# Recurrent stage at a new block of tokens: the next keys scanned ahead of two mixes, an output norm put off by one step, and the attention's weights loaded in two parts

## The chip, the cores and the metric

The kernel runs on the 8 cores of one Trainium2 chip. Each core takes one of the 8 batch elements (2048 tokens of 1024 features) from start to end; the cores exchange nothing and share only the memory. The metric is the device time, in microseconds, of the slowest core. In the profile PE is TensorE (PEld its weight loads), DVE is VectorE, ACT is ScalarE, POOL is GpSimd and SP is SyncE, which here only issues DMAs; GpSimd issues DMAs too, those that cast from f32 to bf16.

## The reference

```python
# part 1, on x normalised (HIDDEN 1024, B 8, T 2048)
xk = x * time_mix_k + x_prev * (1.0 - time_mix_k)     # xv, xr alike
k = xk @ W_k.T;  v = xv @ W_v.T;  r = sigmoid(xr @ W_r.T)
# over t, per channel, with w = time_decay, u = time_first:
p = max(pp, u + k_t)
wkv_t = (exp(pp-p)*aa + exp(u+k_t-p)*v_t) / (exp(pp-p)*bb + exp(u+k_t-p) + 1e-9)
p2 = max(w + pp, k_t)
aa, bb, pp = exp(w+pp-p2)*aa + exp(k_t-p2)*v_t, exp(w+pp-p2)*bb + exp(k_t-p2), p2
x1 = x + layernorm((r * wkv) @ W_o.T)
# part 2, on y = layernorm(x1): two layers, each of
#   token shift, qkv, l2 norm, rotary, local attention (window 512, 8 heads of 64), wo, residual
#   token shift, layernorm, w1 (1024 to 2*2730), a * gelu(g), w2, residual
out = x1 + layernorm(part2(layernorm(x1)))
```

## The kernel before

The program of each engine is written out by hand: a function per engine calls small helpers in the order in which the engine is to work, and every helper waits on the semaphores of what it needs. Nothing reorders these calls, so the order within an engine's function is the order of the work around the change. There are three stages in a row: the recurrent part (`rwkv_*`, `front_g`, `front_y`), and then, for each of two layers, the attention (`attn_*`) and the gated network (`ffn_*`).

The recurrent stage holds channels in the partitions and time along the free axis. It goes over 4 blocks of 512 tokens, and in each block over 4 pairs of 128 output channels: `NPS` = 16 steps, `ps`, of which `ps` = 4, 8 and 12 begin a new block. One step does, for its pair:

- TensorE: V into `pr`, the transpose of a token tile, K of the next step into `pk`, R into `pr`, and the output product of token tile `ps - 5` into `po`.
- VectorE: `pp_v` scans the running maximum of the keys (`PP`), `dd_v` makes `DD`, `d12_v` two clamped differences `E1` and `DP`, `state_v` the scans `BB` and `AA` and the quotient's `QD`. Between them stand the closing products of the step before (`av_v`, `sv_v`, `nm_v`, `nq_v`, `wk_v`), the statistics of the token tile 6 ahead (`bn1_v`, `ag1_v`) and those of output tile g = `ps - 6` (`bn2_v`, `ag2_v` give m2) and its residual sum (`z_v`).
- ScalarE: `sg_s` a sigmoid of `DD`, `rstd1_s` the root r2 of tile g, `e_s` the two exponentials `E1` and `E2`, `vt_s` and `ht_s` copies out of PSUM, `h_s` the input norm of tile `ps + 6` (`HT`), `y0_s` the output norm of tile g (`ZJ` a sum of squares, r3 a root, then `X1T` and `Z`), `rq_s` a reciprocal by logarithm and exponential, `rg_s` a sigmoid of R. Sigmoid, and logarithm with exponential, have different tables; each change is a table load, that the profile lists at the line of the instruction that needs it.
- GpSimd: copies of one column each that carry the scans from block to block (`carry_g` before a scan, `carry2_g` after), the negated means that `h_s` and `y0_s` wait for (`n1_g`, `n3_g`, and `nz_g` for a difference of means), and the store of each normed tile as bf16 (`y16_g`).

In the last step of a block VectorE also makes `DX`, the difference of neighbouring tokens of the next block (`dx_v`), and the three mixes `XK`, `XV`, `XR` out of it: ScalarE scales `DX` by the mix weights, eight instructions a mix (`sc_s`), and VectorE adds `H` (`mix_v`). K of the new block needs the mix of `XK`, V that of `XV`, R that of `XR`.

Behind the steps the last output tiles, 10 to 15, are normed in a loop of their own. In step 15 GpSimd issues the loads of the attention's weights, `WQKV` (from L1755) and `WOF`; their SBUF lies where the recurrent stage's weights and mixes were. SP loads the rotary table `RT` behind the store of tile 11, and GpSimd multiplies it (`rt_g`, L1767) ahead of its operations for tile 14. The attention's first matmuls wait for `wa_in`; its first ScalarE instruction, `SQ` (L1443), comes behind the norm of tile 15. SP's loads of the token tiles (`xa_y` into `XA`, `xb_y` into `XB` for the residual) and its stores are one queue as well.

## Time and profile before

| | us |
|---|---|
| median of three runs (1881.05 to 1884.1) | 1883.37 |
| the profiled execution | 1881.12 |
| its span on the slowest core, core 0 | 1879.2 |
| spans of the other cores | 1868.2 to 1875.8 |
| busy on core 0: TensorE, VectorE, ScalarE, GpSimd | 1626.0, 1055.5, 868.7, 557.7 |

The span runs from the first to the last instruction of the core and the rest of the execution's time lies around it. The rows below give start and duration in microseconds, measured from the start of the span on core 0. A name such as `MV` stands for several small buffers. The steps before the change start (VectorE's first scan `PP`) at 121.60 for step 4, 212.88 for step 8 and 311.11 for step 12; the recurrent stage ends at about 439.

### The profile page before, as it was taken

The page shows a single profiled execution, that of the slowest core. Times are in us where ns is not written, and L with a number is a line of the kernel's source. Part 1 is how long each engine was busy: PE and PEld are TensorE (multiplying, and loading weights), DVE is VectorE, ACT ScalarE, POOL GpSimd, SP SyncE. Part 2 cuts the span into 40 slices and gives each one's busy share as a digit, 9 for nine tenths or more (in the row PEclk, how much of TensorE's full clock was granted, in tenths as well). Part 3 has the DMA queues.
Part 4 walks back from the last instruction along what each step waited for, and adds up shares of the span by engine and source line. Part 5 has one row for each costly group of instructions (what it writes and reads, how often), then busy time and mean ns, then how long its engine had stood idle before and what let it go on. Part 6 is the DMA issues. An engine that isn't in the chain of part 4 may idle for free.

```text
span 1879.2 us, 31982 instructions; the slowest of 8 cores (1868.2 to 1879.2 us)
## 1 busy us (share of the span) xinstructions
PE 1626.0 (87%) x9713; PEld 810.2 (43%) x9904; DVE 1055.5 (56%) x1688; ACT 868.7 (46%) x1591; POOL 557.7 (30%) x648
## 2 busy tenths in 40 slices
PE   2747575856999979999999998899979999999997
PEld 1323232322556544444444443456644444444443
DVE  6979787965788862423323224788982342424323
ACT  5787888754667752222222212667762222222220
POOL 2212121124978620110201003888711030210302
PEclk9889798987999999999999999999989999999999
DMA  9601131298699959420403146599969530211301
GB/s 194 112 15 53 57 100 46 90 197 196 107 160 179 168 158 194 104 79 8 149 1 107 40 81 146 114 168 179 159 169 196 105 107 18 90 67 34 113 1 68
DMA packets 163260, 203.35 MB, mean 108 GB/s; under 512 B 91666, under 2 KB 104466, under 8 KB 163092
## 3 DMA queue, kind: packets, MB, share of 16 engines
q1 hardware_dynamic: 129556, 141.94, 29.0%
q0 software_dynamic: 33536, 59.35, 20.6%
q8 instruction: 83, 1.36, 0.3%
q14 instruction: 85, 0.70, 0.1%
HBM read 176.70 MB, written 54.54 MB: 123 GB/s over the span
## 4 chain that ended last, share of the span: by engine, by line
PE 64%; ACT 10%; issue 10%; DVE 9%; DMA 3%; POOL 2%; SPq 1%; ACTq 0%; DVEq 0%; POOLq 0%
PE bg_l L734 16%; PE by_l L763 16%; PE ba_l L734 15%; PE psa_l L571 5%; PE psa_l L596 2%; PE psa_l L609 2%; DVE MX_l L1084 2%; PE psa_l L645 2%; PE pr L458 1%; PE psa_l L619 1%; ACT PRB_l L1476 1%; PE psa_l L600 1%; DMA RT_l<-rot 1%; ACT XR L1311 1%; DMA HQ_l<-y 1%
## 5 line engine op out<-in xcount | busy, mean ns | idle before, releaser
L1239 DVE SCALAR_TENSOR_TENSOR HACT_l<-ba_l,SMW,GE_l 128x512 bf16<-128x512 f32 x168 | 126.1, 751 | 420.7 <-PE ba_l L734 390.7
L734 PE MATMUL bg_l<-HB_l,W1G_l 128*128 128x512 bf16 x1381 | 331.1, 380 | 1.5
L1577 ACT ACTIVATE GE_l<-bg_l,SMW 128x512 bf16<-128x512 f32 (+1 forms) x176 | 120.9, 687 | 449.5 <-PE bg_l L734 415.9
L734 PE MATMUL ba_l<-HB_l,W1G_l 128*128 128x512 bf16 x1315 | 314.8, 379 | 1.5
L763 PE MATMUL by_l<-W2P_l,HACT_l 128*128 128x512 bf16 x1377 | 305.0, 379 | 1.6
L1877 POOL TENSOR_TENSOR YS_l<-YS_l,B2B_l 128x1024 f32<-128x1024 f32 x32 | 75.5, 2359 | 614.8 <-DMA YS_l<-yb 451.9
L571 PE MATMUL psa_l<-WQKV_l,HQ_l 128*128 128x512 bf16 x717 | 216.0, 394 | 28.4 <-DMA HQ_l<-y 18.8
L1476 ACT ACTIVATE PRB_l<-psa_l,MX_l 128x640 bf16<-128x640 f32 (+4 forms) x256 | 186.1, 728 | 56.9 <-DVE MX_l L1084 40.4
L734 PEld LDWEIGHTS bg_l<-HB_l,W1G_l 128*128 128x128 bf16 x1408 | 138.0, 98 | 167.4 <-issue 2.7
L1084 DVE TENSOR_REDUCE MX_l<-psa_l 128x1 f32<-128x640 f32 (+4 forms) x256 | 188.5, 737 | 36.1 <-PE psa_l L600 20.5
L763 PEld LDWEIGHTS by_l<-W2P_l,HACT_l 128*128 128x128 bf16 x1408 | 137.3, 98 | 163.3
L734 PEld LDWEIGHTS ba_l<-HB_l,W1G_l 128*128 128x128 bf16 x1344 | 131.5, 98 | 158.6
L1256 DVE TENSOR_TENSOR YS_l<-YS_l,by_l 128x512 f32<-128x512 f32 x64 | 44.0, 688 | 170.9 <-PE by_l L763 161.3
L1095 DVE COPY PTB_l<-psa_l 128x640 bf16<-128x640 bf16 (+4 forms) x256 | 114.6, 448 | 30.8 <-PE psa_l L609 23.3
L596 PE MATMUL psa_l<-KR_l,QZ_l 128*128 128x128 bf16 (+3 forms) x483 | 111.7, 288 | 11.1 <-ACT OS_l L1495 8.8
L609 PE MATMUL psa_l<-CBF,PRB_l 128*128 128x128 bf16 x1120 | 106.2, 221 | 14.3 <-ACT PRB_l L1476 10.0
L1495 ACT ACTIVATE OS_l<-psa_l 128x65 f32<-128x65 f32 x256 | 58.1, 227 | 85.4 <-PE psa_l L619 76.2
L458 PE MATMUL pr<-XR,WR 128*128 128x512 bf16 x251 | 69.0, 433 | 31.1 <-ACT VT L1320 30.7
L619 PEld LDWEIGHTS psa_l<-VR_l,PTB_l 128*128 128x128 bf16 x1120 | 65.7, 99 | 68.3 <-issue 22.0
L458 PE MATMUL pk<-XK,WK 128*128 128x512 bf16 x250 | 68.2, 430 | 21.9 <-DVE XK L859 21.5
L619 PE MATMUL psa_l<-VR_l,PTB_l 128*128 128x65 bf16 x1120 | 77.3, 195 | 11.3 <-DVE PTB_l L1095 4.8
L1600 POOL TENSOR_SCALAR MV<-MV 128x1 f32<-128x1 f32 x32 | 27.8, 870 | 199.3 <-ACT MV L1283 190.2
(172 smaller groups left out, 2353.9 us busy)
## 6 DMA issues: line engine op xcount, KB each, us to landing
W1G_l<-w1i POOLq DMA_DIRECT2D x10, 2048.0 KB, 23.5
YR_l<-ya SPq DMA_DIRECT2D x32, 512.0 KB, 5.3
yb<-YR_l SPq DMA_DIRECT2D x32, 512.0 KB, 5.7
YL_l<-yb SPq DMA_DIRECT2D x64, 256.0 KB, 5.1
YS_l<-yb SPq DMA_DIRECT2D x32, 512.0 KB, 3.3
W2P_l<-w2p POOLq DMA_DIRECT2D x10, 1024.0 KB, 47.1
ya<-YS_l SPq DMA_DIRECT2D x16, 512.0 KB, 3.0
out<-YS_l SPq DMA_DIRECT2D x16, 512.0 KB, 3.8
```

The lines of the kernel that those rows point to most:

```text
L458: i = pe.matmul(dst, W[:, kc, oc * 128:oc * 128 + 128], X[:, kc, :], start=(kc == 0), stop=(kc == CH - 1))
L571: i = pe.matmul(R.product("qkv"[w], n), R.HQ[:, n % 2, kc, :], R.WQKV[:, kc, 512 * w:512 * w + 512], start=(kc == 0), stop=(kc == CH - 1))
L596: i = pe.matmul(S[:, 128 * i0:128 * i1], R.QZ[:, n % 3, h, :], R.KR[:, h // 2, ch[i0][0]:ch[i0][0] + i1 - i0, :], start=True, stop=not masked)
L609: i = pe.transpose(R.turned(g)[:, kk * 128:kk * 128 + 128], R.PRB[:, g % 3, kk * 128:kk * 128 + 128], cbf("ident"))
L619: i = pe.matmul(R.ohead(g), R.PTB[:, g % 3, kk * 128:kk * 128 + 128], R.VR[:, ch[kk][0], g % 8, :], start=(kk == 0), stop=(kk == len(ch) - 1))
L734: i = pe.matmul(bank[:], R.W1G[j // 4][:, kc, s_ % 8 * 128: s_ % 8 * 128 + 128], R.HB[:, kc, :], start=(kc == 0), stop=(kc == CH - 1))
L763: i = pe.matmul(R.BY[half][:], R.HACT[:, j, tc * 128:tc * 128 + 128], R.W2P[:, j, half * 512:half * 512 + 512], start=(j == 0), stop=(j == ...
L1084: v.reduce_max(R.MX[:, g % 4:g % 4 + 1], R.score(g)[:, 0:128 * len(window(g // 8))], axis=AX.X, negate=True).then_inc(dve_done.sem, dve_do ...
L1095: v.tensor_copy(R.PTB[:, g % 3, 0:nk], R.turned(g)[:, 0:nk]).then_inc(dve_done.sem, dve_done.tick("pt", l, g))
L1239: v.scalar_tensor_tensor(R.HACT[pr, j, :], (R.BG if last else R.BA)[jp][pr, :], smw(f"b1i{l}")[pr, 2 * j:2 * j + 1], R.GE[pr, jp, :], ALU. ...
L1476: s.activation(R.PRB[:, g % 3, 0:nk], R.score(g)[:, 0:nk], AF.Exp, bias=R.MX[:, g % 4:g % 4 + 1]).then_inc(act_done.sem, act_done.tick("ex ...
L1577: s.activation(R.GE[po, jp, :], R.BG[jp][pi, :], AF.Gelu, bias=smw(f"b1i{l}")[pi, bc:bc + 1]).then_inc(act_done.sem, act_done.tick("gelu", ...
```

## The change

At a new block VectorE no longer makes all three mixes before the next step's scan: only `XK` stays where it was; the mix of `XV` goes behind `dd_v` of the new step, that of `XR` behind its `d12_v`. ScalarE does the input norm `h_s` ahead of `rq_s` in the last step of a block also, and the output norm of tile g of that step is put off to the next step, between `h_s` and `rq_s`; the norm that belongs to that next step goes behind `rq_s`. GpSimd's small operation and store for the tile that is put off move with it, and SP issues the token tile of the next step one step sooner. `WQKV` is loaded in two parts: chunks 0 to 4 at the end of step 14, once the last K product is done, and chunks 5 to 7 in step 15; `WOF` goes behind the store of tile 9. The attention waits for both parts.

```diff
@@ -657,7 +657,7 @@
                     wo_pe(pe, l, n, int(kind[2]), 2 * part, 2 * part + 2)
 
         def attn_pe(pe, l):
-            pe.wait_ge(wa_in[l], 16)
+            pe.wait_ge(wa_in[l], 16 if l else 32)
             for n in range(l, 3):
                 if l == 0 and n == 0:
                     pe.wait_ge(dve_done.sem, dve_done.at("z", NT - 2, 1))
@@ -987,9 +987,13 @@
                 if ps:
                     sv_v(v, ps - 1)
                 dd_v(v, ps)
+                if ps and ps % 4 == 0:
+                    mix_v(v, 1, ps // 4)
                 if ps:
                     nm_v(v, ps - 1)
                 d12_v(v, ps)
+                if ps and ps % 4 == 0:
+                    mix_v(v, 2, ps // 4)
                 if g >= 0:
                     bn2_v(v, g)
                 if ps:
@@ -1016,8 +1020,6 @@
                     if g >= 0:
                         z_v(v, g, 0)
                         z_v(v, g, 1)
-                    mix_v(v, 1, ps // 4 + 1)
-                    mix_v(v, 2, ps // 4 + 1)
             av_v(v, NPS - 1)
             bn2_v(v, 10)
             sv_v(v, NPS - 1)
@@ -1412,20 +1414,20 @@
                     ht_s(s, ps + 5)
                 if last:
                     sc_s(s, 0, ps // 4 + 1)
+                if ps + 6 < NT:
+                    h_s(s, ps + 6)
+                if p == 0 and g > 0:
+                    y0_s(s, g - 1)
+                    rq_s(s, ps)
+                    y0_s(s, g)
                 else:
-                    if ps + 6 < NT:
-                        h_s(s, ps + 6)
-                    if 0 <= g < NT:
+                    if not last and g >= 0:
                         y0_s(s, g)
-                rq_s(s, ps)
+                    rq_s(s, ps)
                 rg_s(s, ps)
                 if last:
                     sc_s(s, 1, ps // 4 + 1)
                     sc_s(s, 2, ps // 4 + 1)
-                    if ps + 6 < NT:
-                        h_s(s, ps + 6)
-                    if 0 <= g < NT:
-                        y0_s(s, g)
             for g in range(10, NT + 1):
                 if g < NT:
                     rstd1_s(s, MV2[:, g % 4, :], dve_done.at("m2", g), "r2", g)
@@ -1685,12 +1687,11 @@
             for ps in range(NPS):
                 q = ps - 6
                 carry_g(g, ps)
-                if q >= 1:
+                if q >= 1 and ps % 4:
                     y16_g(g, q - 1)
                 if ps == NPS - 1:
                     g.wait_ge(pe_done.sem, pe_done.at("v", NPS - 1, 1))
-                    g.wait_ge(dve_done.sem, dve_done.at("mix", 2, NF - 1))
-                    wa_g(g, 0)
+                    wa_g(g, 0, 5, CH)
                 if 0 <= q < NT:
                     negmean_g(g, MV2[:, q % 4, :], act_done.at("r2", q), "n2", q)
                     nz_g(g, q)
@@ -1703,11 +1704,19 @@
                                   ).then_inc(pool_done.sem, pool_done.tick("hc", b))
                 if ps + 6 < NT:
                     n1_g(g, ps + 6)
-                if 0 <= q < NT:
+                if q >= 1 and ps % 4 == 0:
+                    n3_g(g, q - 1)
+                    y16_g(g, q - 1)
+                if q >= 0 and (ps % 4 < 3 or ps + 1 == NPS):
                     n3_g(g, q)
                 carry2_g(g, ps)
+                if ps == NPS - 2:
+                    g.wait_ge(pe_done.sem, pe_done.at("k", NPS - 1, 1))
+                    wa_g(g, 0, 0, 5)
             g.wait_ge(dve_done.sem, dve_done.at("nm", NPS - 1))
             y16_g(g, 9)
+            g.wait_ge(dve_done.sem, dve_done.at("mix", 2, NF - 1))
+            wof_g(g, 0)
             qz_g(g, 0)
             v1_g(g, 0)
             for q in range(10, NT + 1):
@@ -1752,11 +1761,10 @@
             g.dma_start(out=A[l].WOF[:], in_=wof_h[l].rearrange("(kc p) o -> p kc o", p=128)
                         ).then_inc(wof_in[l], 16)
 
-        def wa_g(g, l):
-            g.dma_start(out=A[l].WQKV[:], in_=wqkv_h[l].rearrange("(c p) o -> p c o", p=128)
+        def wa_g(g, l, c0=0, c1=CH):
+            g.dma_start(out=A[l].WQKV[:, c0:c1, :],
+                        in_=wqkv_h[l].rearrange("(c p) o -> p c o", p=128)[:, c0:c1, :]
                         ).then_inc(wa_in[l], 16)
-            if l == 0:
-                wof_g(g, 0)
 
         def rt_g(g, l, fb):
             R = A[l]
@@ -1938,8 +1946,10 @@
                         ).then_inc(zero_out, 16)
             for ps in range(NPS + 6):
                 g = ps - 6
-                if ps + 6 < NT:
+                if ps + 6 < NT and (ps % 4 or ps == 0):
                     xa_y(y, ps + 6)
+                if ps + 7 < NT and ps % 4 == 3:
+                    xa_y(y, ps + 7)
                 if ps == NPS + 2:
                     y.wait_ge(dve_done.sem, dve_done.at("wk", NPS - 1))
                     y.wait_ge(pool_done.sem, pool_done.at("bo", NPS - 1))
```

ScalarE, from the last instructions of step 7 into step 8 (`MV1` belongs to the input norm, `MV3` to the output norm, `MV2` to r2). Before:

```order
L1329 ACTIVATE RG<-pr 128x512 x2
L1311 ACTIVATE XV<-DX,TM 128x512 x8
L1311 ACTIVATE XR<-DX,TM 128x512 x8
L1280 ACTIVATE MV1<-MV1,SMW 128x1
L1283 ACTIVATE MV1<-MV1 128x1
L1291 ACTIVATE HT<-XA,MV1 128x1024
L1366 ACTIVATE ZJ,MV3<-Z,MV3 128x1024
L1370 ACTIVATE MV3<-MV3,SMW 128x1
L1374 ACTIVATE MV3<-MV3 128x1
L1379 ACTIVATE X1T<-Z,MV2 128x1024
L1384 ACTIVATE Z<-Z,MV3 128x1024
L1337 ACTIVATE SG<-DD,NU 128x512 x2
```

With the change:

```order
L1313 ACTIVATE XK<-DX,TM 128x512 x8
L1282 ACTIVATE MV1<-MV1,SMW 128x1
L1285 ACTIVATE MV1<-MV1 128x1
L1293 ACTIVATE HT<-XA,MV1 128x1024
L1355 ACTIVATE QD<-QD,SMW 128x1024
L1360 ACTIVATE RQ<-QD 128x1024
L1331 ACTIVATE RG<-pr 128x512 x2
L1313 ACTIVATE XV<-DX,TM 128x512 x8
L1313 ACTIVATE XR<-DX,TM 128x512 x8
L1339 ACTIVATE SG<-DD,NU 128x512 x2
L1282 ACTIVATE MV2<-MV2,SMW 128x1
```

The input norm now stands behind the scaling of XK, SG follows the scaling of XR, and the output norm of tile 1 (ZJ to Z) is gone from here. Further on in step 8 ScalarE has, with the change:

```order
L1386 ACTIVATE Z<-Z,MV3 128x1024
L1355 ACTIVATE QD<-QD,SMW 128x1024
L1360 ACTIVATE RQ<-QD 128x1024
L1368 ACTIVATE ZJ,MV3<-Z,MV3 128x1024
L1372 ACTIVATE MV3<-MV3,SMW 128x1
L1376 ACTIVATE MV3<-MV3 128x1
L1381 ACTIVATE X1T<-Z,MV2 128x1024
L1386 ACTIVATE Z<-Z,MV3 128x1024
L1331 ACTIVATE RG<-pr 128x512 x2
```

The first row is the end of tile 1's norm; RQ follows it, then the norm of tile 2, and only then RG. In the order before, RG followed RQ, and the norm of tile 2 stood ahead of both.

VectorE, from the end of step 7's residual sum into step 8. Before:

```order
L817 SCALAR_TENSOR_TENSOR Z<-po,MV2,XB 128x512 x2
L859 TENSOR_TENSOR XV<-XV,H 128x2048 x2
L859 TENSOR_TENSOR XR<-XR,H 128x2048 x2
L869 SCALAR_TENSOR_TENSOR PP<-SMW,CPP,pk 128x512
L951 TENSOR_TENSOR UN<-AA,VT 128x1024
L869 SCALAR_TENSOR_TENSOR PP<-SMW,CPP,pk 128x512
L956 TENSOR_TENSOR UN<-UN,SG 128x1024
L880 TENSOR_TENSOR DD<-PP,pk 128x1024
L961 TENSOR_TENSOR UN<-UN,VT 128x1024
L892 TENSOR_SCALAR E1<-DD,SMW 128x512 x2
L897 TENSOR_SCALAR DP<-DD,SMW 128x512 x2
```

With the change:

```order
L817 SCALAR_TENSOR_TENSOR Z<-po,MV2,XB 128x512 x2
L869 SCALAR_TENSOR_TENSOR PP<-SMW,CPP,pk 128x512
L951 TENSOR_TENSOR UN<-AA,VT 128x1024
L869 SCALAR_TENSOR_TENSOR PP<-SMW,CPP,pk 128x512
L956 TENSOR_TENSOR UN<-UN,SG 128x1024
L880 TENSOR_TENSOR DD<-PP,pk 128x1024
L859 TENSOR_TENSOR XV<-XV,H 128x2048 x2
L961 TENSOR_TENSOR UN<-UN,VT 128x1024
L892 TENSOR_SCALAR E1<-DD,SMW 128x512 x2
L897 TENSOR_SCALAR DP<-DD,SMW 128x512 x2
L859 TENSOR_TENSOR XR<-XR,H 128x2048 x2
```

Both scans and DD passed the two mixes; the mix of XV stands behind DD, that of XR behind DP, and the statistics of the output tile (BN_STATS, next row) behind that.

GpSimd, from the carries into step 15. Before:

```order
L1648 COPY CAA<-AA 128x2
L1628 COPY PP<-CPP 128x2
L1632 COPY CPP<-PP 128x2
L1636 COPY BB<-CBB 128x2
L1638 COPY AA<-CAA 128x2
L1727 DMA y_0<-Z 128x1024
L1756 DMA WQKV_l<-wqkv 128x8x1536
L1752 DMA WOF_l<-wof 128x4x1024
L1600 TENSOR_SCALAR MV<-MV 128x1
```

With the change:

```order
L1647 COPY CBB<-BB 128x2
L1650 COPY CAA<-AA 128x2
L1765 DMA WQKV_l<-wqkv 128x5x1536
L1630 COPY PP<-CPP 128x2
L1634 COPY CPP<-PP 128x2
L1638 COPY BB<-CBB 128x2
L1640 COPY AA<-CAA 128x2
L1736 DMA y_0<-Z 128x1024
L1765 DMA WQKV_l<-wqkv 128x3x1536
```

The first five chunks of WQKV went ahead of the carries of step 15 and of the store of tile 8 (`y_0<-Z`); the last three stand where the whole did, and WOF is gone from here to behind the next store.

## Rows read from the trace of the kernel before

**Rows 1.** The page: its first line, and the engines' shares of its chain.
```profile
span 1879.2 us, 31982 instructions; the slowest of 8 cores (1868.2 to 1879.2 us)
...
PE 64%; ACT 10%; issue 10%; DVE 9%; DMA 3%; POOL 2%; SPq 1%; ACTq 0%; DVEq 0%; POOLq 0%
```

**Rows 2.** Timeline of VectorE at step 4: start, duration, instruction [idle before, releaser].
```profile
114.42 2.36 DVE L859 TENSOR_TENSOR XV<-XV,H 128x2048 bf16<-128x2048 bf16 x2 [5.93 <-ACT XV L1311]
119.32 2.36 DVE L859 TENSOR_TENSOR XR<-XR,H 128x2048 bf16<-128x2048 bf16 x2 [2.53 <-ACT XR L1311]
...
128.46 0.68 DVE L904 TENSOR_TENSOR UN<-UN,RQ 128x1024 bf16<-128x1024 bf16 x1
...
131.24 0.21 DVE L783 BATCH_NORM_AGGREGATE MV<-BS 128x2 f32<-128x12 f32 x1
132.55 2.46 DVE L923 TENSOR_TENSOR_SCAN BB<-E,CBB 128x512 bf16<-128x512 f32 x2 [1.10 <-ACT E L1348]
```

**Rows 3.** Timeline of ScalarE at step 4.
```profile
99.80 5.00 ACT L1311 ACTIVATE XK<-DX,TM 128x512 bf16<-128x512 bf16 x8
...
109.33 5.00 ACT L1311 ACTIVATE XV<-DX,TM 128x512 bf16<-128x512 bf16 x8
...
119.24 1.28 ACT L1280 ACT_TABLE_LOAD   x1
```

**Rows 4.** Timeline of GpSimd, two negated means.
```profile
121.29 0.52 POOL L1600 TENSOR_SCALAR MV<-MV 128x1 f32<-128x1 f32 x1 [29.45 <-ACT MV L1283]
...
135.78 2.13 POOL L1600 TENSOR_SCALAR MV<-MV 128x1 f32<-128x1 f32 x1 [10.26 <-ACT MV L1283]
```

**Rows 5.** Timeline of ScalarE from step 7 to step 9.
```profile
195.98 1.14 ACT L1353 ACTIVATE QD<-QD,SMW 128x1024 f32<-128x1024 f32 x1
...
214.39 1.13 ACT L1366 ACTIVATE ZJ<-Z,MV 128x1024 bf16<-128x1024 f32 x1
...
217.43 1.24 ACT L1384 ACTIVATE Z<-Z,MV 128x1024 f32<-128x1024 f32 x1
...
226.59 1.06 ACT L1320 ACTIVATE VT<-pr 128x512 bf16<-128x512 f32 x2
...
242.75 1.33 ACT L1337 ACTIVATE SG<-DD,NU 128x512 bf16<-128x512 f32 x2
```

**Rows 6.** Timelines of ScalarE and VectorE at steps 12 and 13.
```profile
308.63 1.14 ACT L1366 ACTIVATE ZJ<-Z,MV 128x1024 bf16<-128x1024 f32 x1
...
324.00 2.46 DVE L923 TENSOR_TENSOR_SCAN BB<-E,CBB 128x512 bf16<-128x512 f32 x2 [0.35 <-ACT E L1348]
...
334.00 1.21 DVE L880 TENSOR_TENSOR DD<-PP,pk 128x1024 f32<-128x1024 f32 x1
```

**Rows 7.** Timelines of GpSimd, VectorE and ScalarE at the stage's end.
```profile
369.34 0.19 POOL L1648 COPY CAA<-AA 128x2 bf16<-128x2 bf16 x1 [2.46 <-DVE AA L944]
...
376.46 0.90 POOL L1756 DMA_DIRECT2D WQKV_l<-wqkv  x1 [2.84 <-DVE DP L897]
...
398.20 0.73 DVE L817 SCALAR_TENSOR_TENSOR Z<-pk,MV,XB 128x512 f32<-128x512 f32 x1
...
426.01 2.33 POOL L1767 TENSOR_TENSOR RT_l<-RT_l,QKS_l 128x1024 f32<-128x1024 f32 x1 [11.89 <-DMA RT_l<-rot]
...
438.91 0.58 ACT L1443 ACTIVATE SQ_l<-psa_l 128x512 f32<-128x512 f32 x1
```

**Rows 8.** DMA: WQKV's landing (KB, us); GpSimd's queue at 408.65:416.7; RT's landings.
```profile
WQKV_l<-wqkv POOLq DMA_DIRECT2D x1, 3072.0 KB, 29.1
...
q0 software_dynamic: 448, 0.87, 60.8%
...
DMA to landing us min/median/max: 4.1/8.1/18.1
```

**Rows 9.** The two gated networks: us, each engine's busy time (instructions), PEclk, DMA, GB/s.
```profile
700.00:1150.00 450.00, 447.74 (x2115) 206.95 (x2157) 121.47 (x167) 93.04 (x154) 52.86 (x38) 1.00 0.39 91
...
1420.00:1879.00 459.00, 446.79 (x2109) 206.22 (x2150) 156.61 (x232) 101.88 (x186) 71.16 (x32) 0.99 0.29 79
```

## The prediction

> **What bounds the kernel now.** The page says that TensorE's line holds 64% of the chain that ended last [rows 1]; that is the attention and the gated network, from about 440 us on, which the change does not touch. So I read the first stage by itself, in the timelines of VectorE, ScalarE and GpSimd from 95 to 445 us. It has 16 steps, and at steps 4, 8 and 12 a new block of 512 tokens begins. There VectorE stops twice: at step 4 it sits 5.93 us before the mix of XV and 2.53 us before that of XR, both times for ScalarE [rows 2], whose queue holds eight scalings for each mix, 5.00 us a set, and then two more table loads [rows 3]. Only behind these mixes does VectorE scan the new keys, although TensorE has had them for long. So a new block is a walk along ScalarE: what counts is when it can give E2, for which the scan BB waits, and VT.
>
> At the end of the stage the wait is another. GpSimd stands 11.89 us for the rotary table RT, with the block norm's small operations queued behind it, and ScalarE stands for those; from the table's landing at 426.0 it is 12.9 us to the first square of the attention at 438.91 [rows 7]. The table is late because the DMA engines are full: the load of WQKV takes 29.1 us, and while RT is in flight GpSimd's queue holds 60.8% of the engines' time; at its quickest such a table lands in 4.1 us [rows 8].
>
> **The change, part by part.** All edits of code order cost no instruction. I walk each boundary from the end of the scaling of XK.
>
> *Step 4.* Before: XK ends at 104.8. Now the norm of the token tile ahead (HT) comes next: two small operations, 0.6 us; GpSimd's negated mean; HT, 1.15 us. The mean is a 128x1 operation that took 0.52 us once and 2.13 us under VectorE's scans [rows 4]; here it falls under a scan too, so I take both as ends, and a middle of 1.5. HT then ends at 107.3 to 108.9. From the start of XK's set to that of XV's it was 9.53 us (99.80 to 109.33), 4.9 of them the set itself, since the instructions overlap a little; so RQ, a table load and RG take 4.63 [rows 3]. Now XV starts at 111.9 to 113.5, XR ends 9.8 later, at 121.7 to 123.3. Next is SG, with the sigmoid table still loaded since RG, so two loads of 1.28 us are gone. VectorE has by then scanned the keys and made DD, so SG needs nothing: SG 1.35, table 1.29, E1 and E2 1.95, E2 ends at 126.3 to 127.9. VectorE meanwhile has the mix of XR, 2.3, and what lay from 128.46 to 131.45, two products and a tile's statistics, 3.0; of it nothing waits on ScalarE, and it is ready at 126.9 to 128.4. BB started at 132.55 [rows 2]; it now starts 4.15 to 5.65 us sooner. **Middle 4.9 us.**
>
> *Step 8.* Here ScalarE was also full behind the boundary: from XK's end at 195.98 to SG of step 9 at 242.75 it idled little [rows 5]. The same walk gives XR ended at 213.0 to 214.6 and SG at 214.35 to 215.95; the second statistics of the old block (bn2) now come behind the mix of XR on VectorE, and 2.1 us behind its end, so m2 is at 217.5 to 219.1, and VT starts at 221.3 to 222.9 where it was 226.59: 3.7 to 5.3 us ahead. Then the bill: the output norm of tile 1, which stood behind XR from 214.39 to 218.67, is now in step 8, 4.2 us, and step 8 has its own too. From VT to the next SG it was 16.16 us; now 20.3. SG of step 9 comes at 241.6 to 243.2. Behind it DD of step 9 waits for the carry on GpSimd, which waits for r3 of tile 2, now behind RQ; and the x tile of step 9 is issued behind the store of tile 2, where the statistics already waited for it. I take 1.0 to the bad and 0.6 to the good. **Middle -0.2 us:** the gain of this boundary is only put off and paid back. What is late next is SG of step 9, on ScalarE.
>
> *Step 12.* No token tile is ahead here, and VectorE was the bound behind it. Sigmoid scalings end at 308.63 [rows 6]; SG ends at 309.96, the mix of XR at 311.05, m2 at 313.1, table and root to 315.0, E2 at 316.95, BB at 317.1 where it was 324.00 [rows 6]: 6.9 us. Of this the order RQ, norm of tile 6, RG gives some back: r3 of tile 6 comes at 326.3, GpSimd's carries take 1 to 2 us more, and DD of step 13 starts at 327.4 to 328.4 where it was 334.00 [rows 6]. **5.6 to 6.6, middle 6.1 us.**
>
> *The loads.* WQKV was issued at 376.46. Five eighths now go behind the carries of step 14, at 369.5 (the carry of AA, at 369.34, is their last) [rows 7], 6.9 us ahead of the old issue, the rest at the old place, WOF 20 us later behind the store of tile 9. The queue had its first traffic about 3 us behind the issue and was then never empty, so its end comes up to 6.9 us sooner. While RT is in flight, from 408.65 to 416.7, GpSimd's queue took 0.608 x 8.05 = 4.9 us of the engines [rows 8]; nearly all of it was WOF, and the store of tile 9 behind WOF is another 1.7. So RT lands 6.6 us sooner, less 0.8 for one more DMA issue on GpSimd ahead of n2 of tile 10, which starts the chain up to RT's own issue. **5.8 us.** Ends: -0.8 (the engines are limited by what all eight cores draw, and the relief is eaten), and 9, where the second XB tile's wait takes over (its chain stands 8 us under RT's).
> The extra wait on WQKV (32 for 16) costs nothing: it had landed at 405.6, 22 us before TensorE's first use. The early part stands ahead of the store of y16 tile 8, for which z of tile 10 waits; that z ran at 398.20 [rows 7]: 5/8 of 29.1 us is 18, so the store lands by about 390 and is covered by 8 us; were it not covered, the loss would be what it lands later than 398.
>
> *Sum.* 4.9 - 0.2 + 6.1 + 5.8 = 16.6 us. Behind the stage every core runs its own stream, so this moves the end one for one. The profiled execution took 1881.12 us (span 1879.2); less 16.6 it is 1864.5. The median of the runs was 1883.37, 2.25 above it, so I forecast **1866.8 us**.
>
> Two rules weighed. Row: GpSimd's 128x1 operation takes 0.52 or 2.13 us [rows 4]. The Trainium skill, SBUF — State Buffer, section Who interferes with whom, says that a VectorE operation with two inputs in SBUF and a GpSimd operation that reads SBUF exclude each other for the whole instruction. By that rule the mean at 105.45 waits for the scan that ends at 106.25, which makes HT start at about 106.9, inside my ends; the sum would be 17 instead of 16.6.
> Row: GpSimd's queue held 60.8% against about half for SP's while both were loaded [rows 8]. The Trainium skill, DMA: Bandwidth & Descriptors, section Queues, rings and completion order, says that each engine goes round its queues, a packet at a time, so neither starves. By that rule in even turns WOF's going frees 4.0 us, not 4.9, and the sum is 15.7.
>
> **The rivals.**
> *A: only the boundaries pay.* RT stays as late as it was, because all eight cores pull together and the traffic is merely reshuffled; for it: in the same stretch the engines were full; against: WOF's share is plain. 4.9 - 0.2 + 6.1 - 0.8 = 10.0, so 1873.4 us.
> *B: ScalarE holds every boundary.* The norm put off is paid back at step 12 as at step 8, and the deferred carry holds step 13. For it: step 8's walk; against: from step 12 on it is VectorE's operations for which ScalarE stands idle, and DD started 10.0 us behind BB with no gap. Step 12 then gives 2.6 (the two table loads) and the sum is 4.9 - 0.2 + 2.6 + 5.8 = 13.1, so 1870.3 us. With A as well it is 1876.9.
> *C: more at the end.* RT's landing falls near its quickest and the XB tiles too: 9 and the upper ends, 5.65 + 0.6 + 6.6 + 9 = 21.9, so 1861.5 us.
> *D: slower.* TensorE's granted clock falls in the two gated networks: there it is 1.00 and 0.99 over 450 and 459 us [rows 9]. Each 0.01 is worth 9 us, so from 0.023 lower it eats 16.6 us and 3.8 more. Against it: no instruction of those stages changes its place. 1888 us if it comes.
> *E: no change.* The cores meet at a later limit, such as a weight load of the attention that is paced by the memory, and the first stage's gain becomes a wait. For it: the weight loads of the networks are issued in the attentions by all cores at once; against: TensorE is busy 447.74 of 450 us in the first network [rows 9], so nothing there was late. 1883 us.
>
> **How the numbers follow.** Forecast (all of the sum within 3 us) 0.48, A 0.15, B 0.15, C 0.12, D 0.04, E 0.06. The range must hold the forecast, A, most of B and most of C: 1860.5 to 1875.5 us. A measurement of this kernel tells some 0.2%, 3.8 us: faster 0.90, same 0.06, slower 0.04.
>
> **What would show it.** VectorE's scan PP of steps 4, 8 and 12 stands ahead of the mixes of XV and XR; no table load between XR and SG; BB of step 4 about 4.9 us sooner from the start of the stage; at step 9 a new wait of VectorE, DD for GpSimd's PP, of 5 to 7 us; step 12's BB, counted from XK's last scaling, 6.9 us sooner; GpSimd's wait for RT near 6 us instead of 11.9, and the first square of the attention near 422. I am wrong if that square comes later than 430, if step 9 is more than 1 us behind, or if the square is early and the end is not.

## The result, and the profile after

| | before | with the change |
|---|---|---|
| median of 18 runs, us | 1883.32 | 1877.8 |
| ratio, 95% interval | | 0.9952, 0.9939 to 0.9965 |
| profiled execution, us (span) | 1881.12 (1879.2) | 1875.05 (1873.2) |
| mean span of the eight cores | 1873.9 | 1865.2 |
| first square of the attention, mean over the cores | 437.1 | 428.5 |

The kernel is faster by 9.0 us (6.6 to 11.5), a time of about 1874; in six of the 18 runs cores of one die ran slower, which the ratio leaves out and the median of 1877.8 does not. The forecast was 16.6 us, and the end of its range 1875.5.

The page of the change (slowest core 3) and its cores (span, granted clock):

```profile
span 1873.2 us, 32169 instructions; the slowest of 8 cores (1858.5 to 1873.2 us)
...
PE 69%; ACT 10%; issue 8%; DVE 8%; DMA 3%; POOL 1%; SPq 1%; ACTq 0%; DVEq 0%; POOLq 0%
```

```profile
core 0: 1858.5 us, clock 0.953
...
core 2: 1869.1 us, clock 0.937
core 3: 1873.2 us, clock 0.939
core 4: 1860.4 us, clock 0.962
```

Core 0, on which the prediction was worked out, is 20.7 us shorter and is now the quickest; cores 2 and 3 have a lower clock and set the time. So one core against itself misleads here, and I use means over the eight cores below. The rows are of core 0, as ahead of the prediction.

Step 4, VectorE, with the change (answers to [rows 2]):

```profile
103.79 2.45 DVE L944 TENSOR_TENSOR_SCAN AA<-E,CAA,UN 128x512 bf16<-128x512 f32 x2
106.16 2.34 DVE L859 TENSOR_TENSOR XK<-XK,H 128x2048 bf16<-128x2048 bf16 x2
112.56 1.28 DVE L869 TENSOR_TENSOR_SCAN PP<-SMW,CPP,pk 128x512 f32<-128x512 f32 x1 [4.07 <-PE pk L458]
...
116.87 1.22 DVE L880 TENSOR_TENSOR DD<-PP,pk 128x1024 f32<-128x1024 f32 x1
119.56 2.36 DVE L859 TENSOR_TENSOR XV<-XV,H 128x2048 bf16<-128x2048 bf16 x2 [1.47 <-ACT XV L1313]
...
124.46 2.36 DVE L859 TENSOR_TENSOR XR<-XR,H 128x2048 bf16<-128x2048 bf16 x2 [0.35 <-ACT XR L1313]
...
129.69 2.46 DVE L923 TENSOR_TENSOR_SCAN BB<-E,CBB 128x512 bf16<-128x512 f32 x2
```

ScalarE and GpSimd there ([rows 3, 4]):

```profile
108.69 1.24 ACT L1293 ACTIVATE HT<-XA,MV 128x1024 bf16<-128x1024 f32 x1 [3.02 <-POOL CBB L1647]
...
114.46 5.00 ACT L1313 ACTIVATE XV<-DX,TM 128x512 bf16<-128x512 bf16 x8
...
124.26 1.32 ACT L1339 ACTIVATE SG<-DD,NU 128x512 bf16<-128x512 f32 x2
```

```profile
105.84 2.70 POOL L1602 TENSOR_SCALAR MV<-MV 128x1 f32<-128x1 f32 x1 [14.02 <-ACT MV L1285]
```

The order is as foretold: keys scanned and DD made ahead of the two mixes, SG right behind the scaling of XR with no table load, BB bound by VectorE's own work. But BB is 2.86 us sooner, not 4.9: ScalarE stands 3.02 us for the negated mean, which lasts until XK's mix is over. (The row of HT names the copy of CBB, GpSimd's next operation; what HT waits for in its code is the mean.)

Steps 9 and 12, VectorE (DD of step 9, its token tile, and four rows of steps 12 and 13; [rows 5, 6]):

```profile
236.46 1.22 DVE L880 TENSOR_TENSOR DD<-PP,pk 128x1024 f32<-128x1024 f32 x1 [5.88 <-POOL PP L1630]
...
243.10 1.29 DVE L778 BATCH_NORM_STATS2 BS<-XA 128x6 f32<-128x512 f32 x2 [0.64 <-DMA XA<-x]
...
298.59 1.28 DVE L869 TENSOR_TENSOR_SCAN PP<-SMW,CPP,pk 128x512 f32<-128x512 f32 x1 [1.44 <-PE pk L458]
...
307.93 2.35 DVE L859 TENSOR_TENSOR XR<-XR,H 128x2048 bf16<-128x2048 bf16 x2
...
316.23 2.46 DVE L923 TENSOR_TENSOR_SCAN BB<-E,CBB 128x512 bf16<-128x512 f32 x2 [0.35 <-ACT E L1350]
...
326.71 1.22 DVE L880 TENSOR_TENSOR DD<-PP,pk 128x1024 f32<-128x1024 f32 x1 [0.41 <-POOL PP L1630]
```

ScalarE at the same places:

```profile
240.15 1.33 ACT L1339 ACTIVATE SG<-DD,NU 128x512 bf16<-128x512 f32 x2
...
307.04 1.32 ACT L1339 ACTIVATE SG<-DD,NU 128x512 bf16<-128x512 f32 x2
...
425.12 0.58 ACT L1445 ACTIVATE SQ_l<-psa_l 128x512 f32<-128x512 f32 x1
```

GpSimd at the stage's end ([rows 7]), and below it the DMA queues from 403 to 412.2, while RT is in flight (packets, MB, share; [rows 8]):

```profile
389.25 0.77 POOL L1761 DMA_DIRECT2D WOF_l<-wof  x1
...
412.22 2.33 POOL L1775 TENSOR_TENSOR RT_l<-RT_l,QKS_l 128x1024 f32<-128x1024 f32 x1 [6.83 <-DMA RT_l<-rot]
```

```profile
q1 hardware_dynamic: 1570, 1.86, 90.0%
q0 software_dynamic: 218, 0.40, 31.4%
```

Before, in the window of [rows 8], SyncE's queue had:

```profile
q1 hardware_dynamic: 444, 1.34, 45.9%
```

GpSimd's queue gave way, from 60.8% to 31.4%; SyncE's own transfers took its place, from 45.9% (the prediction's "about half", in no row it shows) to 90.0%.

### The profile page after: what moved, and what is told of

Same layout as the page of the kernel before. It is cut to its first block, busy times and chain, and to the rows that moved or that the text cites. A ratio compares the mean times of both kernels' runs of the same rounds, so it can differ in the third digit from the quotient of the medians.

```text
span 1873.2 us, 32169 instructions; the slowest of 8 cores (1858.5 to 1873.2 us)
## 1 busy us (share of the span) xinstructions
PE 1674.0 (89%) x9904; PEld 817.7 (44%) x9904; DVE 1054.9 (56%) x1688; ACT 862.4 (46%) x1585; POOL 562.3 (30%) x649
## 3 DMA queue, kind: packets, MB, share of 16 engines
q0 software_dynamic: 33552, 59.35, 20.7%
## 4 chain that ended last, share of the span: by engine, by line
PE 69%; ACT 10%; issue 8%; DVE 8%; DMA 3%; POOL 1%; SPq 1%; ACTq 0%; DVEq 0%; POOLq 0%
PE bg_l L734 16%; PE by_l L763 16%; PE ba_l L734 15%; PE psa_l L571 6%; PE psa_l L596 3%; PE psa_l L609 2%; PE psa_l L645 2%; PE pr L458 2%; PE pk L458 2%; DVE MX_l L1086 2%; DMA HQ_l<-y 1%; PE psa_l L619 1%; ACT PRB_l L1478 1%; PE psa_l L600 1%; PE po L473 1%
## 5 line engine op out<-in xcount | busy, mean ns | idle before, releaser
L734 PE MATMUL bg_l<-HB_l,W1G_l 128*128 128x512 bf16 x1408 | 334.9, 381 | 0.0
L571 PE MATMUL psa_l<-WQKV_l,HQ_l 128*128 128x512 bf16 x768 | 234.5, 405 | 21.3 <-DMA HQ_l<-y 14.1
L596 PE MATMUL psa_l<-KR_l,QZ_l 128*128 128x512 bf16 (+3 forms) x496 | 115.8, 291 | 12.6 <-ACT OS_l L1497 11.3
L458 PE MATMUL pr<-XV,WV 128*128 128x512 bf16 x256 | 69.6, 434 | 30.3 <-ACT RG L1331 16.8
L458 PE MATMUL pk<-XK,WK 128*128 128x512 bf16 x256 | 77.2, 469 | 21.0 <-DVE XK L859 21.0
L596 PEld LDWEIGHTS psa_l<-KR_l,QZ_l 128*128 128x128 bf16 x496 | 46.4, 98 | 91.2 <-issue 67.1
```

The source lines that it names most:

```text
L458: i = pe.matmul(dst, W[:, kc, oc * 128:oc * 128 + 128], X[:, kc, :], start=(kc == 0), stop=(kc == CH - 1))
L571: i = pe.matmul(R.product("qkv"[w], n), R.HQ[:, n % 2, kc, :], R.WQKV[:, kc, 512 * w:512 * w + 512], start=(kc == 0), stop=(kc == CH - 1))
L596: i = pe.matmul(S[:, 128 * i0:128 * i1], R.QZ[:, n % 3, h, :], R.KR[:, h // 2, ch[i0][0]:ch[i0][0] + i1 - i0, :], start=True, stop=not masked)
L734: i = pe.matmul(bank[:], R.W1G[j // 4][:, kc, s_ % 8 * 128: s_ % 8 * 128 + 128], R.HB[:, kc, :], start=(kc == 0), stop=(kc == CH - 1))
```

## Where the microseconds came, and how much an execution moves them

This table is made from the rows of all eight cores: how much sooner than before DD of a step starts, and the first square SQ, both counted from DD of step 3 (untouched by the change); then the measured gain of the time, (1 - ratio) x 1882, with its interval. The change was profiled twice. A difference of the table smaller than that between its two rows is not shown by one profile.

| us sooner than before | DD 5 | DD 9 | DD 11 | DD 13 | DD 15 | SQ | time |
|---|---|---|---|---|---|---|---|
| forecast, summed | 4.9 | 4.7 | 4.7 | 10.8 | 10.8 | 16.6 | 16.6 |
| the change | 3.0 | 0.5 | 1.3 | 5.6 | 5.3 | 8.7 | 9.0 (6.6 to 11.5) |
| the change again | 3.0 | 1.3 | 2.5 | 7.5 | 7.2 | 10.7 | 9.4 (6.2 to 12.8) |
| boundaries only | 3.0 | 2.1 | 2.8 | 8.0 | 7.7 | 5.6 | 6.6 (4.1 to 9.2) |
| loads only | 0.0 | 0.1 | 0.3 | 0.3 | 0.3 | 2.9 | 2.8 (1.1 to 4.7) |
| table behind norm | 3.0 | 1.5 | 2.4 | 8.0 | 7.7 | 12.9 | 10.9 (7.5 to 14.1) |
| root first | 5.4 | 6.3 | 7.5 | 13.7 | 13.4 | 16.0 | 14.7 (12.0 to 17.1) |
| tile sooner | 3.0 | 1.9 | 3.7 | 9.4 | 9.0 | 12.5 | 10.5 (7.0 to 13.9) |
| norm kept | 2.9 | 4.3 | 4.7 | 7.8 | 7.5 | 10.5 | 8.8 (5.5 to 12.2) |
| WOF last | 3.0 | 0.8 | 1.6 | 7.3 | 7.0 | 12.6 | 5.8 (3.4 to 8.1) |
| all three | 5.5 | 5.8 | 6.8 | 12.8 | 12.5 | 23.1 | 18.6 (14.1 to 23.1) |
| carry first | 3.0 | 5.0 | 2.7 | 8.7 | 8.3 | 11.4 | 11.3 (8.8 to 13.7) |
| put off at 12 only | 3.0 | 4.2 | 4.6 | 10.7 | 10.6 | 14.2 | 13.2 (10.7 to 15.8) |
| best | 5.6 | 8.9 | 8.8 | 15.4 | 15.2 | 26.0 | 23.5 (19.9 to 27.3) |

## The experiments

Each is the kernel with the change and one edit, but for the two parts by themselves.

**Boundaries only, loads only.** The first takes the hunks of the loads back (`wa_in` at 16, one `wa_g` and `wof_g` in step 15 behind the last mix); the second has them alone on the kernel before.

> The change at the three block boundaries alone; the attention's weights are loaded as before, in one piece with WOF behind it. In the trace of the change the scan DD of step 15 starts 5.3 us sooner than before as a mean over the eight cores, where the prediction had 10.8. Theory 1 (the terms of the sum were too big, and what the stage gains reaches the end one for one): DD of step 15 again about 5.3 us sooner, the first square of the attention 4.5 to 6 us sooner, and the time 5.3 us below before, about 1878. Theory 2 (the boundaries are worth what the prediction said, and a later stage gives it back): the first square 9 to 11 us sooner and the end only 5. Theory 3 (the early loads are what disturbs the boundaries' gain): the time 8 to 11 us below before.

> The order at the boundaries as before; only WQKV in two parts and WOF behind the store of tile 9. Theory 1: DD of step 15 within 0.5 us of before, the first square 3.4 us sooner as a mean over the cores (it gained 8.7 with the change, 5.3 of them already there at step 15), the time about 1880. The prediction's own size is 5.8 us, about 1877.5. Rival: the relief is eaten by the other cores' traffic, the first square within 1 us of before and the time 1883; then the 3.4 us belong to the boundaries.

Ratios 0.9965 (0.9951 to 0.9978) and 0.9985 (0.9975 to 0.9994): 6.6 and 2.8 us, together 9.4 where the change has 9.0 and 9.4. Theory 1 stands for both: the terms were too big and add up; nothing behind the stage takes 7 us (from the first square to the end it is 1435.8 us with the boundaries alone, 1436.8 before). In detail it is less even. With the boundaries alone DD of step 15 is 7.7 us sooner and the first square only 5.6: the loads, no longer early enough, give 2.1 back. On core 0 of that kernel GpSimd stood 14.40 us for RT, more than before the change:

```profile
420.77 2.33 POOL L1772 TENSOR_TENSOR RT_l<-RT_l,QKS_l 128x1024 f32<-128x1024 f32 x1 [14.40 <-DMA RT_l<-rot]
```

**The table's multiplication behind the norm.**

```diff
-                if q == NT - 2:
-                    rt_g(g, 0, 0)
...
                     n3_g(g, q - 1)
+                if q == NT:
+                    rt_g(g, 0, 0)
```

> The change, and GpSimd's multiplication of the rotary table put behind its last operation for tile 15, so that the norm of tiles 14 and 15 no longer stands behind the landing of RT. Theory (the wait for RT is what ends the recurrent stage, 6.8 to 9.6 us on the cores of the changed kernel): the wait ahead of the negated mean of tile 14 goes, and the first square comes 5 to 8 us sooner, held next by the transposed loads HQ, for which TensorE waits until 420.6 on core 3, its first products 3 us behind; the time 5 to 8 us below the change, about 1868. Rival (the stage's end is set by the loads of HQ and WQKV, or by the rotary multiplication when the attention needs it): the first square comes sooner by less than 2 us, or it does and the end does not.

Ratio 0.9942 (0.9925 to 0.996): 1.5 to 1.9 us under the change, inside the intervals, so at the end not shown. The wait for RT is gone, but the first square is only 2.2 us sooner than with the change again (4.2 than in the change's first profile), not 5 to 8: as the rival had it, behind that wait stands the second gate, TensorE waiting for the transposed loads (core 3):

```profile
419.02 6.33 PE L571 MATMUL psa_l<-WQKV_l,HQ_l 128*128 128x512 bf16 x20 [9.28 <-DMA HQ_l<-y]
```

**The root ahead of the scaling of XK.**

```diff
                 if last:
+                    if ps + 6 < NT:
+                        rstd1_s(s, MV1[:, ps + 6, :], dve_done.at("m1", ps + 6),
+                                "r1", ps + 6)
                     sc_s(s, 0, ps // 4 + 1)
                 if ps + 6 < NT:
-                    h_s(s, ps + 6)
+                    h_s(s, ps + 6, not last)
```

> The change, and in the last step of a block the two small operations for the root r1 of the input norm ahead of the scaling of XK, so that GpSimd has its negated mean done by the end of the scaling. In the trace of the change ScalarE stands 3.41 us at step 4 and 2.18 us at step 8 for that mean, which took 3.09 and 1.86 us under VectorE's scan AA and the mix of XK (the prediction had 1.5 for it). Theory 1 (that wait is what step 4 lacked): BB of step 4 2.7 to 3.4 us sooner than with the change, so 6 us sooner than before; of it and of the 1.5 us at step 8 some part is lost in step 9, where VectorE waits for the token tile and for TensorE; the time 2 to 4 us below the change. Rival (VectorE bounds the boundary now, and the wait only moves): BB of step 4 less than 1 us sooner and no gain at the end.

Ratio 0.9922 (0.9909 to 0.9936). GpSimd's mean on core 0, then ScalarE's HT:

```profile
100.80 0.50 POOL L1606 TENSOR_SCALAR MV<-MV 128x1 f32<-128x1 f32 x1 [8.71 <-ACT MV L1285]
```

```profile
105.48 1.22 ACT L1294 ACTIVATE HT<-XA,MV 128x1024 bf16<-128x1024 f32 x1
```

The wait is gone (HT at 105.48 for 108.69). DD of step 5 is 2.4 us sooner than with the change and, against what I wrote, nothing of step 8's part is lost: DD of step 9 is 5.0 sooner than with the change again, since the same mean stood in step 7. The time is 5.3 to 5.7 us below the change: more than the 2 to 4 expected, and the most that any single edit gave. It isn't the size of the prediction's error, as the edit takes the whole mean out of the way, of which the prediction had counted 1.5 us at each of the two boundaries.

**The token tiles 11 and 15 a step sooner.**

```diff
-                if ps + 6 < NT and (ps % 4 or ps == 0):
+                if ps + 6 < NT and (ps % 4 > 1 or ps < 2):
                     xa_y(y, ps + 6)
-                if ps + 7 < NT and ps % 4 == 3:
+                if ps + 7 < NT and ps and ps % 4 in (0, 3):
                     xa_y(y, ps + 7)
```

> The change, and SyncE issues the token tiles 11 and 15 one step sooner too, in steps 4 and 8 ahead of the stores of that step. With the change VectorE stands 0.64 to 2.03 us (mean 1.30 over the cores) at step 9 for XA of tile 15, where before it stood 0.38 to 0.80 on three cores and not at all on five. Theory (that wait is a part of what step 8 pays back): it goes, BB of step 9 comes about 1 us sooner, and the end 0.5 to 1.2 us sooner. Rival (ScalarE holds step 9 anyway): the wait goes and DD of step 11 does not move by more than 0.3 us.

Ratio 0.9944 (0.9926 to 0.9963). The wait at step 9 is gone on all cores, BB of step 9 starts at 244.8 as a mean for 246.8 and 246.3 with the change, and the table has DD of step 11 1.2 us sooner than with the change again. The time, 1.1 to 1.5 us less, is inside the intervals.

This run also shows what holds step 9. Where the scan BB waits for ScalarE's E2, it starts 0.17 us behind E2's end, on all cores before the change and here. With the change it starts 0.18 to 1.43 us behind E2 (mean 0.72), without an idle moment of VectorE: on five cores it was VectorE's own work behind the late tile that came last. BB of step 9 on core 0, here and then with the change:

```profile
244.31 2.46 DVE L923 TENSOR_TENSOR_SCAN BB<-E,CBB 128x512 bf16<-128x512 f32 x2 [0.28 <-ACT E L1350]
```

```profile
245.82 2.46 DVE L923 TENSOR_TENSOR_SCAN BB<-E,CBB 128x512 bf16<-128x512 f32 x2
```

**The norm kept in its own step.** ScalarE and GpSimd:

```diff
-                if p == 0 and g > 0:
-                    y0_s(s, g - 1)
-                    rq_s(s, ps)
-                    y0_s(s, g)
-                else:
-                    if not last and g >= 0:
-                        y0_s(s, g)
-                    rq_s(s, ps)
+                if not last and g >= 0:
+                    y0_s(s, g)
+                rq_s(s, ps)
                 rg_s(s, ps)
                 if last:
                     sc_s(s, 1, ps // 4 + 1)
                     sc_s(s, 2, ps // 4 + 1)
+                    if g >= 0:
+                        y0_s(s, g)
...
                 carry_g(g, ps)
-                if q >= 1 and ps % 4:
+                if q >= 1 and ps % 4 == 0:
+                    n3_g(g, q - 1)
+                if q >= 1:
                     y16_g(g, q - 1)
```

> The change without the put-off output norm: tiles 1 and 5 are normed in steps 7 and 11 again, behind the scaling of XR (GpSimd's small operation for them behind the carries, so that DD does not wait for it); the input norm stays ahead of RQ, the scans ahead of the mixes. The prediction's view: at step 8 the norm put off is paid back in full, so DD of step 9 comes within 1 us of the change, while at step 12, where VectorE set the pace behind the boundary, putting it off was most of the gain, so without it the end is 3 to 4 us later than with the change. Rival 1 (the norm put off costs more than it gives, through the carry behind it on GpSimd, for which DD of step 9 waited 5.9 us): DD of step 9 is 2 us or more sooner than with the change, and the end not later. Rival 2 (putting it off is most of the gain everywhere): 6 us or more later.

Ratio 0.9953 (0.9935 to 0.9971): the same time. The prediction's view misses on both of its numbers. Rival 1 has both right (DD of step 9 more than 2 us sooner, the end not later), but not its reason: the carry costs little, as the run "the carries ahead of n3" shows below. Against the change again it is 3.0 us ahead at DD 9, and by DD 13 level: putting tile 1's norm off costs about 3 us at step 8, putting tile 5's off gives nearly 2 back from DD 11 to DD 13, and the two nearly cancel.

**WOF behind RT.** `wof_g(g, 0)` moves from behind `y16_g(g, 9)` to behind `rt_g(g, 0, 0)`.

> The change, and WOF is issued behind the multiplication of RT, some 25 us later than with the change, so that no weight load of GpSimd's queue is in flight with RT at all. The prediction had 4.9 us for WOF's going and measured together with the split 3.4. Theory (RT lands late because of what GpSimd's queue moves): RT lands 2 to 4 us sooner than with the change, the first square 2 to 3 us sooner, the end as well. Rival (the last loads are limited by the stores, the transposed loads and what all the cores draw): RT within 1 us of the change. WOF itself must not be late: the first product with it comes some 30 us behind the first square.

Ratio 0.9969 (0.9957 to 0.9982), 3 us above the change by the middles of intervals that overlap, though the first square is 2 us sooner than with the change again. RT came 46.0 us behind DD of step 15 where it was 49.1 and 49.0: the theory's first half. But the end does not follow, because TensorE stands a second time, for the third transposed load (core 3, both stands):

```profile
413.00 13.38 PE L571 MATMUL psa_l<-WQKV_l,HQ_l 128*128 128x512 bf16 x48 [11.92 <-DMA HQ_l<-y]
438.27 2.29 PE L571 MATMUL psa_l<-WQKV_l,HQ_l 128*128 128x512 bf16 x5 [11.89 <-DMA HQ_l<-y]
```

With the change the same core had them at

```profile
420.61 14.94 PE L571 MATMUL psa_l<-WQKV_l,HQ_l 128*128 128x512 bf16 x48 [9.91 <-DMA HQ_l<-y]
437.48 2.79 PE L571 MATMUL psa_l<-WQKV_l,HQ_l 128*128 128x512 bf16 x10 [1.94 <-DMA HQ_l<-y]
```

7.6 us of lead at the first are gone at the second. That WOF, now in flight, delays this load is not shown: in the next run WOF is long there, and TensorE stands 7.2 to 11.4 us for the same load. Nor does it account for the 3 us more of time: the mean span of this profiled execution, 1864.7, is that of the change (1865.2), and its cores 4 and 5 had a clock of 0.94.

**Root first, table behind the norm, HQ ahead of the tables.** SyncE's two `hq_y` go ahead of `tables_y`, with the edits of "the root ahead of the scaling of XK" and "the table's multiplication behind the norm".

> The change with the root r1 ahead of the scaling of XK, the table's multiplication behind the norm of tile 15, and the transposed loads HQ of the first two tiles ahead of the tables in SyncE's queue. With the table's multiplication put back alone, the wait for RT went and TensorE stood 9 to 16 us for HQ (until 419 to 423) instead. Theory (two gates stand 2 to 4 us apart at the stage's end, RT and HQ, and each hides the other's removal): with both gone the first square follows the norm of tile 15, 4 to 6 us sooner than with the root alone (421.5 as a mean), and the time 4 to 6 us below that kernel, about 1863. Rival (the data come no sooner whatever the order, as the DMA engines are full): less than 2 us.

Ratio 0.9901 (0.9877 to 0.9925). The first square, at 413.9, is 7.6 us sooner than with the root alone (7.1 by the table, which counts from step 3), more than expected, and follows the norm of tile 15 without a gap; the time is 3.9 us lower, just under what I expected. HQ ahead of the tables was not run by itself. The rest goes to the third transposed load, for which TensorE stood 9.45 us until 424.41 on core 0:

```profile
424.41 1.87 PE L571 MATMUL psa_l<-WQKV_l,HQ_l 128*128 128x512 bf16 x4 [9.45 <-DMA HQ_l<-y]
```

**The change again.** No edit.

> The change itself, beside the three kernels of this call. Theory (the gain is 5.5 to 7.5 us at the boundaries and 2.5 to 3.5 of the loads, and nothing behind the stage gives it back): ratio to the kernel before between 0.994 and 0.9965; DD of step 15 5.3 to 7.6 us sooner as a mean over the cores, the first square 8 to 10 us sooner, and the mean span less the mean time of the first square again 1436 to 1438 us, as it was before, with the change and in five of its variants. Rival (a later stage gives some back): that difference 3 us or more above the 1436.8 of before.

Ratio 0.995 (0.9932 to 0.9967). Mean span less mean first square: 1436.8 before, 1436.8 with the change, 1436.0 here, 1435.8 and 1436.7 with each part alone. The first square was 10.7 us sooner where I had 8 to 10.

**The carries ahead of n3.** At steps 8 and 12 `n3_g(g, q)` moves behind the next step's `carry_g`.

> The change, and at steps 8 and 12 GpSimd's carries into the next step ahead of its small operation for the norm of the same step's tile (n3 of tiles 2 and 6), so that DD of steps 9 and 13 no longer waits behind r3. Theory (the prediction's: what is late in step 9 is SG on ScalarE, the wait of DD beside it costs nothing or a few tenths): DD of step 9 5 to 6 us sooner, SG of step 9 sooner by less than 0.5, DD of step 11 and the end within 1 us of the change. Rival (the carry is what step 8 pays back): DD of step 11 and the end 2 us or more sooner.

Ratio 0.994 (0.9927 to 0.9953). DD of step 9 is 3.7 us sooner, not 5 to 6, as the store of tile 1 (behind Z) stands ahead of the carry as well; SG of step 9 is 0.8 us sooner, DD of step 11 0.3, DD of step 13 1.2; the time's middle is 1.9 us under the change run beside it, inside the intervals. This run alone does not settle who holds step 9, as the token tile took over: VectorE stood 2.55 us for it as a mean (1.32 with the change again). The run "the token tiles a step sooner" shows more: there DD of step 9 still waits 5.88 us for the carry, and BB waits for E2 on all eight cores. So the wait for the carry is beside ScalarE's path, as the prediction had it.

**Put off at step 12 only.** `if p == 0 and g > 0` becomes `if ps == 12`, tile 1 is normed in step 7, GpSimd's calls follow.

> The change, with the output norm of tile 1 left in step 7 (behind the scaling of XR) and only that of tile 5 put off to step 12. With no norm put off, from DD of step 8 to DD of step 9 it was 30.3 us and from DD of step 12 to DD of step 13 27.5; with both put off 32.4 and 24.4: it costs about 2 to 3 us at step 8 and gives about 3 at step 12, and the two kernels were equally fast. Theory: the two add, and this kernel has the better of both: DD of step 9 about 233, DD of step 13 3 us sooner than with the change, and the end 2 to 3 us below the change. Rival (what is saved in step 8 is lost again in steps 9 to 11, where VectorE waits for TensorE and the token tile): DD of step 13 and the end within 1 us of the change.

Ratio 0.993 (0.9916 to 0.9943): 3.8 us below the change run beside it, by the middles of intervals that overlap a little. DD of step 13 is 3.2 us sooner than with the change again. The two add, as the theory said.

**Best.** All that helped, together, as listed in the expectation.

> All that helped, together: the root r1 ahead of the scaling of XK, the norm put off at step 12 only, GpSimd's carries of step 13 ahead of n3 of tile 6, the token tiles 11 and 15 a step sooner, HQ ahead of the tables, the table's multiplication behind the norm of tile 15. From the kernel with the first, fifth and last of these (ratio 0.9901) less 1 us for the tiles and 2 to 3 us for the norm: about 1859, ratio 0.987 to 0.989, first square at 409 to 411. Rival (the attention takes no more: from the first square at 413.9 to the end that kernel needed 3.6 us more than the 1436.8 of before): the first square comes sooner, but the time stays at 1862 or above.

Ratio 0.9875 (0.9855 to 0.9894), 23.5 us below before, faster than both kernels. The first square is at 411.0, mean span less first square 1438.1.

## Why the prediction came out as it did

**The side and the main mechanism were right; the size was not, and in each term a step missed.** 16.6 us were forecast, 9.0 and 9.4 measured. The time from the ratio, about 1874, is inside the range by 1 us, and that is owed to the range's width, not to the sum; the median of all 18 runs, 1877.8, is outside. Rival A's 1873.4 is nearer in number than the forecast, but not by its mechanism: the loads did pay. No rival had the true one, that every term came out lower: step 4 gave 3.0 us in both profiles (4.9 forecast), step 8 took 1.7 and 0.5 away (0.2 forecast), step 12 gave 4.3 and 5.0 (6.1), and the loads 3.4 and 3.5 (5.8).

- **"it now starts 4.15 to 5.65 us sooner" (step 4): missed, 3.0.** The step that failed is the price of the negated mean, "both as ends, and a middle of 1.5": it took 2.70 us on core 0 and 2.7 to 3.1 on the others. It was issued at 105.84 under the scan AA, which ended at 106.24, and went on to 108.54, while the mix of XK ran from 106.16 to 108.50. I had weighed the rule of the Trainium skill (SBUF — State Buffer, section Who interferes with whom: a VectorE operation with two inputs in SBUF and a GpSimd one that reads SBUF exclude each other) against the scan alone, and let HT start at 106.9. The trace agrees with the rule if it is walked on to the next VectorE instruction: HT at 108.69. The ends taken from two rows with other neighbours bounded nothing. With the root first, 2.4 us came back at step 4. A smaller part of the miss on core 0 is the scaling of XK, which began at 100.20 where it had begun at 99.80.
- **"The gain of this boundary is only put off and paid back" (step 8, -0.2): right at SG, missed behind it.** As a mean SG of step 9 went from 242.9 to 240.6, 2.3 sooner, of which 2.4 came from the steps before (DD of step 7): -0.1. The wait of DD for the carry was 5.88 us, as foretold, and cost little. But VectorE then stood 1.30 us as a mean for the token tile (0.22 before), which I had named and held, together with the carry, to 1.0 at the worst. So "what is late next is SG of step 9, on ScalarE" held on three cores of the first profile; on the five others the tile came last. DD of step 9 itself was only 0.5 and 1.3 sooner. The other order would have been better: the norm of tile 1 should have stayed.
- **"5.6 to 6.6, middle 6.1 us" (step 12), with BB 6.9 us sooner: missed, 4.3 and 5.0, with BB 5.5 sooner.** From the end of XR's scaling to BB it was 15.27 us as a mean and is 9.79 and 9.65, 5.5 sooner. I let the mix of XR follow its scaling at once. But the scan PP waits for TensorE's K of the new block (1.44 us on core 0, 2.71 on core 3; before the change it did not wait), so the mix of XV, DD and the clamps push the mix of XR behind the scaling's end: by 0.8 us on core 0, by 2.1 on core 3, by 1.5 as a mean, which is about what BB lacks.
- **The loads, 5.8: missed, 3.4 and 3.5.** From DD of step 15 to the first square it was 65.3 us as a mean and is 62.0 and 61.9. On core 0, whose rows I used, it is 6.8 us less, on core 4 0.2. Before, the landings of RT lay between 421.6 and 426.4, and I had taken a late one for all: the four cores where it landed behind 426 (0, 3, 5, 6) gained 5.0 us as a mean, the four others 1.7 (5.2 and 1.8 in the second profile). And on core 0 SyncE's own traffic filled what WOF freed (45.9% to 90.0%); what that cost, no run separates. The "first square of the attention near 422" held nowhere in the first profile (425 to 431), where on four cores it came later than the 430 that I had set as the limit; in the second it was 423 to 430.5.
- **"This moves the end one for one": right**, as a mean over cores, in both executions.
- **An execution moves it too.** DD of step 11 was 1.3 us sooner once and 2.5 the other time. Core 0's windows from 95 to 270 (us, each engine's busy time, granted clock, DMA share, GB/s), in the first profile of the change and in the second:

```profile
95.00:270.00 175.00, 128.19 (x480) 52.58 (x491) 149.80 (x194) 141.39 (x205) 30.51 (x70) 0.76 0.18 55
```

```profile
95.00:270.00 175.00, 120.25 (x511) 51.04 (x510) 151.51 (x198) 143.44 (x206) 31.68 (x71) 0.86 0.18 55
```

The same part of the program at 0.76 and 0.86 (0.86 before), a mean of stretches at 1.2 and 2.4 GHz; and from 480 to 700 core 3 had 0.94 the first time and 1.00 the second. From its first square to its end that core needed 1442.1 us the first time against 1431.8. That the clock is what moved DD of step 11 is likely, but not shown. Rival D, a lower clock in the gated networks, did not come; a lower clock in the recurrent stage and the first attention did, in one profile of two. The kernel before had cores with a mean clock down to 0.933 as well in some of the runs beside later experiments, so the change is not needed for it.

## What to carry to other kernels

Walk a small operation on GpSimd past every VectorE instruction that it may meet, not only the one it starts under; a 128x1 mean took more here (2.70 to 3.11 us) than two table loads gave (2 x 1.28). Price a step on all cores before calling one core's wait the stage's: the same landing lay almost 5 us apart. When a stage ends on two loads close together, moving one shows almost nothing until the other moves too (2 us for the table, 7 for both at the first square).

## What was not expected of the hardware

The negated mean, ahead of the scaling of XK, took 0.50 us on six cores and 2.98 us on two (1 and 6), in the same program. On the six it began 0.85 us behind the start of VectorE's two scans BB, on the two 1.25 us behind it, 0.4 later, and there it was over only with VectorE's QD (on core 1 at 105.50, QD at 105.44). A sub-microsecond shift decides which VectorE instruction it waits out.
